# Quantile searches that finish on eight candidates of a partition, and 28 x1 tiles loaded from the first search on

### What is the reference?

```python
x1 = x + gnn(layernorm(x))            # linear W, b, then a degree-normed sum over the edges
h2 = layernorm(layernorm(x1)) * ln_g + ln_b
a1 = max(quantile(abs(h2), 0.995), 1e-5)          # over all 10000*1024 values
h  = round_clip_int8(h2, a1) @ ternary(w1).T      # 64 hidden
g  = gelu(h)
a2 = max(quantile(abs(g), 0.995), 1e-5)           # over all 10000*64 values
out = x1 + round_clip_int8(g, a2) @ ternary(w2).T
```

### Which lines change?

In both searches the first rounds (7 of 19 in the first, 16 of 31 in the second) count over all candidates. Then the values above the remaining window are counted once, those in it are masked, the eight largest of each partition are taken with one `max`, and the other rounds (12 and 15) count over those eight. If a partition may hold more than eight in the window, the flag for the full search is set. The first search has 19 rounds in place of 20; its guard values move into the waits of the rounds (`aside`), and two of its counts to ScalarE. The x1 buffer of 40 tiles is allocated from the first search on: 28 tiles are loaded there, behind the first eight h2 tiles, and the last 12, which share their room with h2 buffers and scratch, while the second search runs.

```diff
-        def round(self, dve, st, total, n, count, first=False):
+        def round(self, dve, st, total, n, count, first=False, aside=None):
...
+            if aside:
+                aside()
             dve.wait_ge(self.summed, n + 1)
...
+    lay.close()
     first = ExitStack()
-    h2_buf = sb(first, "h_in", [P, 8, D])
+    RES, EARLY = 40, 28
+    xres = sb(first, "x1_resident", [P, RES, D])
+    h2_buf, spare = xres[:, EARLY:EARLY + 8, :], xres[:, EARLY + 8:RES, :]
+    s_res = sem(first, "x1_resident_loaded")
+
+    def load_resident(sp, lo, hi):
+        for k in range(lo, hi):
+            sp.dma_start(xres[:, k, :], x1_dram[k * P:(k + 1) * P, :]).then_inc(s_res, 16)
+
     h2_in = [sem(first, f"h_loaded{i}") for i in range(8)]
...
-        WBITS = 20
+        WBITS, WIDE = 19, 7
...
+        w1n, w2n = spare[0:H, 0, :], spare[:, 1, 0:DC * H].rearrange("p (k h) -> p k h", h=H)
+        w1q, wjunk = spare[0:H, 2, 0:D // 2].bitcast(BF16), spare[:, 1, DC * H:D].bitcast(BF16)
+        w2q = spare[:, 2, D // 2:D].bitcast(BF16).rearrange("p (k a h) -> p k a h", a=2, h=H)
+        below = spare[:, 3, 0:TILES * 8]
...
                 sp.dma_start(w2n[:, :, :], w2_in.rearrange("(k p) h -> p k h", p=P)).then_inc(s_small, 16)
                 for k in range(8):
                     sp.dma_start(h2_buf[:, k, :], h2_dram[k * P:(k + 1) * P, :]).then_inc(h2_in[k], 16)
+                load_resident(sp, 0, EARLY)
...
             def _(act):
+                nc.scalar.activation(below[:, :], cand[:, :], ACT.Sign, bias=nlow[:, 0:1], accum_out=held[:, 0:1]).then_inc(s_abs, 1)
+                act.wait_ge(s_abs, 1)
+                nc.scalar.activation(below[:, 0:TILES], cand[:, :].rearrange("p (t k) -> p t k", k=8)[:, :, 7], ACT.Sign,
+                                     bias=nlow[:, 0:1], accum_out=held[:, 1:2]).then_inc(s_abs, 1)
                 act.wait_ge(s_small, 32)
+                act.wait_ge(s_abs, 2)
...
-                pe.wait_ge(s_part, 4)
-                nc.tensor.matmul(psum[:, 0:4], ones[:, :], part[:, :], start=True, stop=True).then_inc(s_tot, 1)
-                pe.wait_ge(s_abs, 2)
-                nc.tensor.matmul(pgs[:, 0:1], ones[0:H, :], wabs[0:H, 0:1], start=True, stop=True)
-                nc.tensor.matmul(pgs[:, 1:2], ones[:, :], wabs[:, 1:2], start=True, stop=True).then_inc(s_gs, 1)
+                pe.wait_ge(s_part, 2)
+                nc.tensor.matmul(psum[:, 0:2], ones[:, :], part[:, :], start=True, stop=True).then_inc(s_tot, 1)
                 for n in range(WBITS):
+                    if n == 3:
+                        pe.wait_ge(s_abs, 4)
+                        nc.tensor.matmul(pgs[:, 0:1], ones[0:H, :], wabs[0:H, 0:1], start=True, stop=True)
+                        nc.tensor.matmul(pgs[:, 1:2], ones[:, :], wabs[:, 1:2], start=True, stop=True)
+                        nc.tensor.matmul(pgs[:, 2:4], ones[:, :], held[:, :], start=True, stop=True).then_inc(s_gs, 1)
+                    if n == WIDE:
+                        pe.wait_ge(s_above, 1)
+                        nc.tensor.matmul(pab[:, 0:1], ones[:, :], above[:, 0:1], start=True, stop=True).then_inc(s_aboves, 1)
+                        pe.wait_ge(s_above, 2)
+                        nc.tensor.matmul(plost[:, 0:1], ones[:, :], above[:, 1:2], start=True, stop=True).then_inc(s_aboves, 1)
...
-                    find.sum_up(pe, psum[:, 4:5], n)
...
-                dve.wait_ge(s_part, 2)
-                v.tensor_scalar(junk[:, :], cand[:, :], brk[:, 0:1], None, ALU.is_ge, ALU.add,
-                                accum_out=part[:, 2:3]).then_inc(s_part, 1)
-                dve.wait_ge(s_part, 3)
-                v.tensor_scalar(junk[:, 0:TILES], cand[:, :].rearrange("p (t k) -> p t k", k=8)[:, :, 7], brk[:, 0:1], None,
-                                ALU.is_ge, ALU.add, accum_out=part[:, 3:4]).then_inc(s_part, 1)
...
-                st.link(v.tensor_scalar(step[:, 2:3], brk[:, 1:2], brk[:, 0:1], step[:, 1:2], ALU.subtract, ALU.mult))
...
-                st.link(v.tensor_tensor(chk[:, 2:3], tot[:, 2:3], find.k[:, :], ALU.is_lt))
-                st.link(v.tensor_scalar(chk[:, 3:4], tot[:, 3:4], 0.0, None, ALU.is_gt))
-                st.link(v.tensor_copy(chk[:, 4:5], flags[:, 0:1]))
-                st.link(v.tensor_scalar(chk[:, 5:6], step[:, 2:3], float(1 << WBITS), None, ALU.is_ge))
-                st.link(v.tensor_scalar(chk[:, 6:7], brk[:, 0:1], 2.0 ** -60, None, ALU.is_lt))
-                st.link(v.tensor_reduce(flags[:, 1:2], chk[:, 1:7], AX, ALU.max))
                 st.link(v.tensor_scalar(find.k[:, :], find.k[:, :], 1.0, None, ALU.max))
-                dve.wait_ge(s_gs, 1)
-                st.link(v.tensor_scalar(gam[:, :], pgs[:, :], 1.0 / (H * D), EPS_Q, ALU.mult, ALU.add))
-                v.reciprocal(wrec[:, :], gam[:, :]).then_inc(s_gam, 1)
                 find.start(st)
-                find.rounds(dve, st, psum[:, 4:5], lambda cnt, thr: v.tensor_scalar(
-                    junk[:, :], whole[:, :], thr, None, ALU.is_ge, ALU.add, accum_out=cnt))
+
+                def scales():
+                    dve.wait_ge(s_gs, 1)
+                    st.link(v.tensor_scalar(gam[:, :], pgs[:, 0:2], 1.0 / (H * D), EPS_Q, ALU.mult, ALU.add))
+                    v.reciprocal(wrec[:, :], gam[:, :]).then_inc(s_gam, 1)
+
+                def overflown():
+                    dve.wait_ge(s_aboves, 2)
+                    st.link(v.tensor_scalar(chk[:, 7:8], plost[:, 0:1], 0.0, None, ALU.is_gt))
+
+                aside = {
+                    1: lambda: st.link(v.tensor_scalar(step[:, 2:3], brk[:, 1:2], brk[:, 0:1], step[:, 1:2], ALU.subtract, ALU.mult)),
+                    2: lambda: st.link(v.tensor_scalar(chk[:, 5:6], step[:, 2:3], float(1 << WBITS), None, ALU.is_ge)),
+                    3: lambda: st.link(v.tensor_scalar(chk[:, 6:7], brk[:, 0:1], 2.0 ** -60, None, ALU.is_lt)),
+                    4: scales,
+                    5: lambda: st.link(v.tensor_scalar(chk[:, 2:3], pgs[:, 2:3], float(P * TILES * 8), 0.5, ALU.add, ALU.mult)),
+                    6: lambda: st.link(v.tensor_tensor(chk[:, 2:3], chk[:, 2:3], find.k[:, :], ALU.is_lt)),
+                    WIDE + 1: lambda: st.link(v.tensor_scalar(chk[:, 3:4], pgs[:, 3:4], -float(P * TILES), None, ALU.is_gt)),
+                    WIDE + 2: overflown,
+                    WIDE + 3: lambda: st.link(v.tensor_copy(chk[:, 4:5], flags[:, 0:1])),
+                    WIDE + 4: lambda: st.link(v.tensor_reduce(flags[:, 1:2], chk[:, 1:8], AX, ALU.max)),
+                }
+                for n in range(WIDE):
+                    find.round(dve, st, psum[:, 0:1], n, lambda cnt, thr: v.tensor_scalar(
+                        junk[:, :], whole[:, :], thr, None, ALU.is_ge, ALU.add, accum_out=cnt), first=(n == 0), aside=aside.get(n))
+
+                v.tensor_tensor(edge[:, 0:1], find.trial[:, :], find.bit[:, 1:2], ALU.subtract)
+                st.link(v.tensor_tensor(edge[:, 1:2], find.trial[:, :], find.bit[:, 1:2], ALU.add))
+                v.tensor_scalar(junk[:, :], whole[:, :], edge[:, 1:2], None, ALU.is_ge, ALU.add,
+                                accum_out=above[:, 0:1]).then_inc(s_above, 1)
+                dve.wait_ge(s_above, 1)
+                st.link(v.scalar_tensor_tensor(out=junk[:, :], in0=whole[:, :], scalar=edge[:, 1:2], in1=whole[:, :],
+                                               op0=ALU.is_lt, op1=ALU.mult))
+                st.link(v.max(near[:, :], junk[:, :]))
+                v.tensor_scalar(above[:, 1:2], near[:, 7:8], edge[:, 0:1], None, ALU.is_ge).then_inc(s_above, 1)
+                dve.wait_ge(s_aboves, 1)
+                st.link(v.tensor_tensor(find.k[:, :], find.k[:, :], pab[:, 0:1], ALU.subtract))
+                for n in range(WIDE, WBITS):
+                    find.round(dve, st, psum[:, 0:1], n, lambda cnt, thr: v.tensor_scalar(
+                        junk[:, 0:8], near[:, :], thr, None, ALU.is_ge, ALU.add, accum_out=cnt), aside=aside.get(n))
 
...
-            qs = sb(c, "h_q", [P, 4, D], BF16)
-            qt = sb(c, "h_qT", [P, 4, D], BF16)
+            qs, qt = (spare[:, k:k + 2, :].rearrange("p a d -> p (a d)").bitcast(BF16).rearrange("p (a d) -> p a d", d=D)
+                      for k in (0, 2))
...
 
-        first.close()
...
-
-        RES = 40
-        xres = sb(top2, "x1_resident", [P, RES, D])
-        s_res = sem(top2, "x1_resident_loaded")
         with ExitStack() as c:
-            junk = sb(c, "r2_junk", [P, PAIRS * 16], BF16)
-            chk = sb(c, "r2_chk", [P, 2])
+            masked = sb(c, "r2_masked", [P, PAIRS * 16])
+            junk = masked[:, :].bitcast(BF16)[:, 0:PAIRS * 16]
+            near = sb(c, "range2_near", [P, 8])
+            edge = sb(c, "range2_edge", [P, 2], I32)
+            above = sb(c, "range2_above", [P, 3])
...
+            LEFT = 15
             find = Search(c, "range2", 1)
-            psum = ps(c, "range2_sums", [P, 2])
```

(146 more changed lines are left out.)

### What does the profiler show before the change?

One profiled execution on the slowest core, in us unless ns is written; L12 is line 12 of the kernel. 1 busy time (PEld: TensorE's weight loads), 2 busy tenths in 40 slices (PEclk: granted clock), 3 DMA queues, 4 the chain that ended last, 5 costly groups with the idle time before them and its releaser, 6 DMA issues. The chain is left out here.

```text
span 1438.3 us, 24851 instructions
## 1 busy us (share of the span) xinstructions
PE 1148.5 (80%) x7475; PEld 632.2 (44%) x7475; DVE 1233.3 (86%) x2591; ACT 737.0 (51%) x969; POOL 632.5 (44%) x394
## 2 busy tenths in 40 slices
PE   1699999999999999999999999999801888113232
PEld 1555554555555555555555555555401676100000
DVE  8777799899999999998889889888567999778887
ACT  8355556565656566666566656656310999100000
POOL 1244654656565656565656565655341233000000
PEclk9799999999999999999999999999955999555555
DMA  3224434444444444444444444443230997889999
GB/s 149 104 103 147 156 109 146 161 146 160 146 160 146 160 146 160 146 160 146 157 145 152 139 154 148 155 144 114 97 134 17 325 382 301 332 332 399 413 415 389
DMA packets 77577, 273.14 MB, mean 190 GB/s; under 512 B 11068, under 2 KB 11076, under 8 KB 77540
## 3 DMA queue, kind: packets, MB, share of 16 engines
q1 hardware_dynamic: 59236, 210.74, 41.2%
q10 hardware_dynamic: 11264, 40.97, 7.0%
q0 software_dynamic: 7040, 21.00, 4.7%
HBM read 149.74 MB, written 122.92 MB: 190 GB/s over the span
## 5 line engine op out<-in xcount | busy, mean ns | idle before, releaser
L880 PE MATMUL prod<-Whi,yhi 128*128 128x512 f16 x1264 | 376.7, 380 | 2.8 <-PEq L376 2.8
L880 PE MATMUL prod<-Wlo,yhi 128*128 128x512 f16 x1264 | 376.4, 379 | 0.0
L880 PE MATMUL prod<-Whi,ylo 128*128 128x512 f16 x1264 | 376.4, 379 | 0.0
L802 POOL TENSOR_TENSOR rows_b<-rows_b,lng 128x1024 f32<-128x1024 f32 x79 | 189.0, 2392 | 102.6 <-ACT rows_b L828 101.7
L296 POOL TENSOR_TENSOR rows_b<-rows_a,rows_b 128x1024 f16<-128x1024 f32 x40 | 85.2, 2131 | 260.5 <-ACT rows_b L284 252.9
L804 POOL TENSOR_TENSOR rows_b<-rows_b,lnb 128x1024 f32<-128x1024 f32 x79 | 188.7, 2388 | 6.2
L880 PEld LDWEIGHTS prod<-Wlo,yhi 128*128 128x128 f16 x1264 | 123.8, 98 | 149.7 <-issue 1.0
L880 PEld LDWEIGHTS prod<-Whi,ylo 128*128 128x128 f16 x1264 | 123.8, 98 | 149.5 <-issue 0.6
L880 PEld LDWEIGHTS prod<-Whi,yhi 128*128 128x128 f16 x1264 | 120.6, 98 | 133.6 <-issue 3.6
L314 PE MATMUL zT<-ident,rows_a 128*128 128x128 f32 x632 | 149.6, 281 | 5.8 <-ACT rows_a L274 3.0
L922 DVE SCALAR_TENSOR_TENSOR mask<-rows_b,brk 128x1024 f32<-128x1024 f32 (+1 forms) x75 | 150.8, 2010 | 1.9 <-ACT rows_b L837 1.9
(11 more groups left out here) (273 smaller groups left out, 1899.2 us busy)
## 6 DMA issues: line engine op xcount, KB each, us to landing
rows_a<-in_x SPq DMA_DIRECT2D x78, 512.0 KB, 4.5
x_rows<-x SPq DMA_DIRECT2D x78, 512.0 KB, 2.9
h_rows<-rows_b SPq DMA_DIRECT2D x78, 512.0 KB, 4.8
h_in<-h_rows SPq DMA_DIRECT2D x78, 512.0 KB, 5.2
x_resident<-x_rows SPq DMA_DIRECT2D x40, 512.0 KB, 15.2
out_rows<-x_resident ACTq DMA_DIRECT2D x40, 512.0 KB, 5.7
o_x<-x_rows SPq DMA_DIRECT2D x38, 512.0 KB, 6.7
out_rows<-o_x ACTq DMA_DIRECT2D x38, 512.0 KB, 6.6
```

What stands on the lines that cost most here:

```text
L802: nc.gpsimd.tensor_tensor(hs[:, b.slot, :], hs[:, b.slot, :], lng[:, :], ALU.mult).then_inc(S["h1_ready"], 1)
L880: last = nc.tensor.matmul(prod[t.odd][:, hh], y[:, t.odd, dd], W[:, d, hh], start=(d == 0 and y is yhi and W is Whi), stop=(d == DC - 1 an ...
```

### How long did it take before?

| What | us |
|---|---|
| Median of three runs | 1438.88 |
| The profiled execution's own time | 1439.98 |
| Its span in the trace | 1438.3 |
| First search, first to last VectorE operation | 1060.2 to 1105.3 |
| Hidden layer, VectorE | 1107.4 to 1226.9 |
| Second search, VectorE | 1227.5 to 1283.3 |
| Output stage | 1285.3 to the end |
| One search round, start to start | 1.75 |

### What happened to the run time?

The kernel now needs 0.84% less time.

The changed kernel took 1427.24 us (median of four, 1424.33 to 1428.12) beside 1438.82 for the one before: ratio 0.9916, 95% interval 0.9899 to 0.9933. It is faster by 11.6 us, inside the range that was given, but 5.7 us above the predicted 1421.5. The profiled execution took 1426.75 us, its span is 1425.0.

The account below looks back on a forecast made before the run. It took both searches as serial VectorE chains and the output stage as transfer-bound; 1438.9 - 7.0 - 9.5 + 2 was given as 1420.4, with links and queueing 1421.5 us, range 1416 to 1429, chance of faster 0.94.

Parts of the forecast that it names:

- The second search: Second search on VectorE: shorter rounds and the removed old guard, less the step between, save net 7.0 us.
- the removed guard: End of the second search: dropping the old guard gives 1.2 us.
- the step between the two kinds of rounds: Between long and short rounds: count, short count, mask, max and small operations cost about 3.9 us in the second search.
- The first search: First search on VectorE: short rounds, a dropped round and setup, less step and possible stalls, save net about 9.5 us.
- the setup: Setup of the first search: weight-sum wait of 1.6, two counts moved to ScalarE, six small operations; gives 4.5 us.
- the turning of the ternary weights: First search: turning these weights now falls between shorter rounds and may stall them by 1 us.
- Early loads against the end of the first search: End of first search: sync engine issues its last early load near 1096, about when the search ends; 2 us including ninth-tile lateness.
- The late ninth tile: Hidden layer: ninth h2 tile queues behind 28 early tiles landing about 1111, wanted about then; part of the 2 us.
- The transfers did catch up: Hidden layer after the late loads: transfers, at 0.88 of the stage, can catch up later.
- The sum: Whole kernel: 1438.9 - 7.0 - 9.5 + 2, given as 1420.4 us, before links and queueing.
- links and queueing: Whole kernel: some more time lost to these, taking the forecast from 1420.4 to 1421.5 us.
- The output stage: Behind both searches: transfers fill 0.99 of its 154 us; traffic unchanged, so it starts earlier and keeps its length.
- The flag for the full search: Either search: over eight candidates in a partition's window forces the full search, over 3,100 us more, about 4,600 in all.

### Why the kernel became faster, and why by less than predicted

**The main cause.** The kernel is faster because the two quantile searches, which are serial chains on VectorE and stand alone on the way to the end, became shorter: the first went from 45.14 to 34.24 us, the second from 55.79 to 48.94. With the long second search put back alone the kernel took 1432.4 us, 5 to 6 more. With both short searches and no early load at all it took 1423.9, and with the early loads but both long searches 1438.7, which is the time of before (ratio 0.9999). All of the gain is the searches'. The share of the first follows from two of these: the kernel with both searches long and early loads (1438.7) and the one with only the second long (1432.4) are 6.3 us apart, although the second of them pays for the longer wait behind the first search that is explained below.

**The second search: right.** The prediction put 15 short rounds at 9.6 us, the removed guard at 1.2 and the step between the two kinds of rounds at -3.9, net 7.0 (the terms add to 6.9); it is 6.9. In the trace the 15 rounds give 9.9 us at 0.66 each, the guard 1.2, and the step costs 3.7 and 0.5 more in the first short round, whose sum came late: two small misses cancel. A short count takes 0.22 us where a long one takes 0.88; the prediction took 0.24.

**The first search: right in kind, 1.4 us too small.** The prediction said 9.5 (its rounded terms add to 9.4), and it is 10.9. The step between rounds costs 3.25 us (3.4 predicted) and the setup gives 4.6 (4.5). It had taken off 1 us for the turning of the ternary weights, which would hold up short rounds; the one round where TensorE's turning shows waited 0.38 in place of 0.27 us. This term of about 1 us is most of the miss. Something else did hold up rounds: while GpSimd rounded these weights, four small VectorE operations were stretched by 1.5 us in all, the longest from 0.22 to 1.07 us. All eight traces have four such operations, and in the kernel before they cost 1.8 us, so this explains next to nothing of the difference. The longest of them after, beside the GpSimd instruction that ended with it:

```profile
1071.67 1.11 POOL L1261 TENSOR_SCALAR x_resident<-x_resident,ffn_inverse 64x1024 f32<-64x1024 f32 x1 [11.58 <-DVE ffn_inverse L1328]
1071.71 1.07 DVE L697 SCALAR_TENSOR_TENSOR range_trial<-range_trial,range_less,range_bit 128x1 f32<-128x1 f32 x1
```

The guard operations that moved into the waits of the rounds cost almost nothing there, mostly under 0.1 us a round.

**Early loads against the end of the first search: the mechanism was named, its size was too small.** The prediction said that the sync engine gets rid of its last load near 1096, about when the search ends, and put 2 us on this and on a late ninth h2 tile together. The search ended at 1093.7 and the issuing at 1097.6; since all engines end the block together, the wait behind the search grew from 2.07 to 5.80 us, 3.7 us in one term. In a second trace of the same kernel it was 6.32, and in the one with the long second search put back 4.86, so the term is 2.8 to 4.2 us. In all three the next stage began 1.95 to 1.98 us behind the last issue. Loading 24 tiles early in place of 28 took the wait back to 2.08 and the time from 1427.1 to 1420.5, measured on one chip. So this wait is the part of the gain that was given back. That 24-tile kernel came within about 1 us of the predicted 1421.5, but that does not bear the forecast out: it lacks a loss that the forecast included. The 54 us that the prediction gives for 40 tiles to land are not in the row that it names, but the trace bears them out: the last is issued at about 1267 and such a load takes a median of 15.2 us.

**The late ninth tile: seen in two of three traces, and small.** With 28 early tiles and a short first search the hidden layer waited 0.3 and 0.2 us for the ninth h2 tile, and not at all in the third trace. The slowest of these loads took 9.0 to 10.6 us to land, against 6.6 before, 8.0 with 24 early tiles and 6.2 with none: they come behind tiles that are still under way. The Trainium skill says in "DMA: Bandwidth & Descriptors", section "Queues, rings and completion order", that on each DMA engine descriptors are consumed in the order of the ring; the longer landing behind 28 queued tiles agrees. The stage then took 120.9 us against 120.1, but between 119.6 and 120.9 over all eight traces, and 119.6 in one with 28 early tiles, so no more than about 1 us can be laid on it. The transfers did catch up, as predicted: no later h2 tile was waited for.

**The sum: added wrongly.** 1438.9 - 7.0 - 9.5 + 2 is 1424.4 and not 1420.4. This slip of 4 us is the largest step that failed: the terms as given, with the same 1.1 us on top for links and queueing, come to 1425.5, 1.7 us under the measured 1427.2. The terms had two errors that partly cancel: 1.3 too little gain in the searches, and 0.8 to 2.2 too little loss at the end of the first. That they cancel is luck. The measured time lies in the range of 1416 to 1429, 1.8 us from its upper end; this range was put around a wrong sum, so that it was met does not speak for the sum.

**The output stage: right that it keeps its length, but not to the microsecond.** The prediction let it start earlier and keep its length. It is bound by transfers (1.00 of its time after, 397 GB/s) and took 153.6 us against 152.9. Over the eight traces, with the same code there, it ran from 152.0 to 156.0 us; one of 155.6 includes 3.2 us for late tiles. Why it varies among the others was not settled. It limits how exactly a difference of a few microseconds can be told from single traces: the 24-tile kernel's lead of 6.6 us is 4.2 us of wait, and most of the rest is this.

**The flag for the full search was not set.** The fear that more than eight candidates of a partition fall in the window, which would have cost thousands of microseconds, did not come true for this input: each search is followed by the next stage within 2.1 to 5.8 us.

### What carries over to other kernels?

When a serial stage shrinks, what was hidden behind it must shrink with it: 28 loads fitted behind a search of 45 us and cost 2.8 to 4.2 us behind one of 34. Look at when the issuing engine ends its last issue, not only at when the data is needed, wherever engines end a block together; and size an early load from both sides, here enough that the late rest fits behind the second search (none early cost 3.2 us of waiting there) and few enough that the issuing ends before the first one (24 did, 28 did not). Whether early loads of the right size pay at all is not fully shown: 24 early took 1420.5 us and none early 1423.9, in line with the 3.2 us of waiting, but their intervals (ratios to the kernel before of 0.9855 to 0.9887 and 0.9885 to 0.9918) just overlap. And add the terms twice.

### What did the runs show of the hardware?

- The sync engine is held while it issues: eight loads of 512 KB took 4.9 us, 0.6 each, and the 28 behind them 31.1. With 16, 24 and 28 such tiles the issuing took 15.9, 25.9 and 31.1 us, 1.25 to 1.3 for each tile more, which is the 1.28 us that 512 KB takes at the 410 GB/s measured in the wait behind it. Over the 40 x1 loads the median from issue to landing is 14.7 us. From these two numbers an estimate: some 11 such loads are under way when the queue holds its engine.
- A count over 8 elements with a threshold operand takes 221 ns, one over 640 takes 880: 1.04 ns an element and about 213 ns that do not shrink. A round of the search fell only from about 1.75 to 1.09 us, since the other three links of the chain (the sum on TensorE and two small operations) stay. The Trainium skill gives 1.0417 ns a column in "Vector Engine (DVE) Microarchitecture Reference", section "5.2 Measured stream behaviour on trn2"; the slope in this trace agrees.
- Small VectorE operations put between a count and the wait for its TensorE sum were nearly free: where nothing was stretched, a long round took 1.74 to 1.81 us with one of 0.15 to 0.27 us in it, and 1.74 or 1.75 without.
- A small VectorE operation can be stretched beside a GpSimd instruction: the one of 0.22 us took 1.07 and ended with a GpSimd instruction of 1.11 us. After the change three of the four stretched ones ended within 0.05 us of the end of a GpSimd instruction, before it two of four. That the GpSimd instruction holds the other is not shown by a run.
